# A pairwise-interaction tower: 32 turned items in place of 16, z added in PSUM, field blocks transposed three items ahead

### Which function is being tuned?

```python
# e: 512 samples x 32 fields x 64, one table look-up per field
p = e[:, ROW_IDX]                                  # 496 pairs of fields
q = e[:, COL_IDX]
z = jnp.einsum('bne,hne,bnh->bn', p, kernel, q)    # kernel: 64 x 496 x 64, one matrix for each pair
h = jnp.concatenate([z, dense_ctx], axis=1)        # 512 x 512
h = jnp.maximum(h @ W_top1 + b_top1, 0.0)          # 512 x 512
h = jnp.maximum(h @ W_top2 + b_top2, 0.0)          # 512 x 256
y = h @ W_top3
```

### What was edited?

Every block pair from 6 on now has turned items, 32 in all: two older blocks (four fields) by the two newer blocks (four fields), for 128 samples. The number of groups falls from 112 to 96; items stay at 128. One turned item is put in after some 2.8 groups, and after some 1.7 from group 66 on, where every second one is summed by GpSimd (8 of the 32). TensorE contracts each older block in matmuls of 256 columns in place of 512. `z_turned` has its own buffer, zeroed at the start of GpSimd's work and no longer between the gathers of blocks 9 and 10. In place of transposing it and adding it with VectorE, TensorE adds it into `z_ps` with matmuls against the identity. Blocks 9 to 15 are transposed and copied three items ahead of their first group.

```diff
-S0 = 10
-NJ = 4
-TURNED = [(j, t) for j in range(NJ) for t in range(BT)]
-GROUPS = [(k, j) for k in range(NK) for j in range(k + k % 2) if k not in range(S0, S0 + 4) or j >= NJ]
+OLDER = {6: 2, 8: 4, 10: 4, 12: 4, 14: 2}
+TURNS = [(k, j) for k in OLDER for j in range(0, OLDER[k], 2)]
+TURNED = [(n, t) for n in range(len(TURNS)) for t in range(BT)]
+GROUPS = [(k, j) for k in range(NK) for j in range(k + k % 2) if j >= OLDER.get(k - k % 2, 0)]
...
+POOL_FROM = 66
+due, n = 0, 0
 for g, (k, j) in enumerate(GROUPS):
     ITEMS += [("group", g)]
-    n = (g - FIRST_GROUP[S0 + 3]) // 2
-    if g % 2 == 1 and 0 <= n < len(TURNED):
+    due += 0.6 if g >= POOL_FROM else 0.36
+    ready = n < len(TURNED) and g >= FIRST_GROUP[TURNS[TURNED[n][0]][0] + 1]
+    if not ready:
+        due = min(due, 1)
+    elif due >= 1 and g + 1 not in FIRST_GROUP and g + 2 not in FIRST_GROUP and g < NG - 4:
         ITEMS += [("turned", TURNED[n])]
+        if g >= POOL_FROM and n % 2 == 1:
+            ON_POOL += [TURNED[n]]
+        due, n = due - 1, n + 1
-ON_POOL = [TURNED[n] for n in (4, 6, 8, 10, 11, 13, 15)]
...
-FIRST_ITEM = {k: ITEM["group", FIRST_GROUP[k]] for k in range(4, NK)}
+FIRST_ITEM = {k: ITEM["group", FIRST_GROUP[k]] - (3 if k >= 9 else 0) for k in range(4, NK)}
...
+            nc.gpsimd.memset(z_turned[:], 0.0).then_inc(z_turned_zeroed, 1)
             pool.wait_ge(zeroed, 1)
...
             for n, k in enumerate(GATHERED):
-                if k == S0:
-                    pool.wait_ge(f_transposed, LOOKED_UP[-1] + 1)
-                    nc.gpsimd.memset(z_turned, 0.0).then_inc(z_turned_zeroed, 1)
...
-            def transpose_turned_z():
+            def add_turned_z():
                 pe.wait_ge(turned_on_pool, len(ON_POOL))
                 pe.wait_ge(turned_on_act, len(ON_ACT))
-                slot_free(pe, FILL["turned z", 0])
                 for s in range(2):
                     for t in range(BT):
-                        last = nc.tensor.transpose(t_ps[:, FILL["turned z", 0] % T_SLOTS, s, P * t:P * (t + 1)],
-                                                   z_turned[:, t, s, :], ident[:])
-                last.then_inc(z_transposed, 1)
+                        nc.tensor.matmul(z_ps[:, s, P * t:P * (t + 1)], z_turned[:, t, s, :], ident[:],
+                                         start=False, stop=False)
...
-                for side in range(2):
-                    half = slice(64 * side, 64 * side + 64)
-                    for a in range(0, P, 32):
-                        last = nc.tensor.matmul(t_ps[a:a + 32, FILL["item", i] % T_SLOTS, side, :],
-                                                feat[half, j, P * t + a:P * t + a + 32],
-                                                k_sb[half, at:at + 4, :].rearrange("p c w -> p (c w)"),
-                                                start=True, stop=True, tile_position=(64 * side, a))
+                for b in range(2):
+                    columns = slice(4 * EMBED * b, 4 * EMBED * (b + 1))
+                    for side in range(2):
+                        half = slice(64 * side, 64 * side + 64)
+                        for a in range(0, P, 32):
+                            last = nc.tensor.matmul(t_ps[a:a + 32, FILL["item", i] % T_SLOTS, side, columns],
+                                                    feat[half, j + b, P * t + a:P * t + a + 32],
+                                                    k_sb[half, at + 2 * b:at + 2 * b + 2, :].rearrange("p c w -> p (c w)"),
+                                                    start=True, stop=True, tile_position=(64 * side, a))
...
             for n in (0, 1):
                 sum_h1((0, 1), n)
+            add_turned_z()
             for m in range(m, NG // BATCH_G):
                 sum_batch(m)
-            pe.wait_ge(z_turned_added, 1)
```

More of the change, by code:

```diff
@@ L44 @@
 NT = 2 * NG
-ITEMS = []
+ITEMS, ON_POOL = [], []
+POOL_FROM = 66
+due, n = 0, 0
 for g, (k, j) in enumerate(GROUPS):
     ITEMS += [("group", g)]
-    n = (g - FIRST_GROUP[S0 + 3]) // 2
-    if g % 2 == 1 and 0 <= n < len(TURNED):
+    due += 0.6 if g >= POOL_FROM else 0.36
[3 more added lines that the diff above has]
+    elif due >= 1 and g + 1 not in FIRST_GROUP and g + 2 not in FIRST_GROUP and g < NG - 4:
         ITEMS += [("turned", TURNED[n])]
+        if g >= POOL_FROM and n % 2 == 1:
+            ON_POOL += [TURNED[n]]
+        due, n = due - 1, n + 1
+assert n == len(TURNED), n
 NI = len(ITEMS)
@@ L66 @@
         K_AT[what, at] = sum(4 if w == "turned" else 1 for w, _ in K_AT)
-NP = NG + 4 * NJ
+NP = NG + 4 * len(TURNS)
 CHUNK = 8
@@ L100 @@
     FILLS += [("block", k) for k in range(4, NK) if i == FIRST_ITEM[k]]
-    FILLS += [("turned z", 0)] if i == NI - 1 else []
     FILLS += [("item", i)]
@@ L108, in z_row, with turned_z_row @@
     return 2 * (t // ROUND) + i, 32 * (t % BATCH_T) + t % ROUND // BATCH_T
-def turned_z_row(j, side, f):
-    return 2 + side, 32 * (f // 2) + 32 - 2 * NJ + 2 * j + f % 2
+def turned_z_row(n, side, i, f):
+    return 2 + side, 32 * f + 32 - 2 * len(TURNS) + 2 * n + i
 def tile_pairs(t):
@@ L151, in dlrm_tower @@
         ids_short = sb("ids_short", [P, len(LOOKED_UP), 2, BATCH], I16)
+        z_turned = sb("z_turned", [P, BT, 2, P])
         ident = sb("ident", [P, P])
@@ L165, in dlrm_tower @@
         table = [w1_sb[:, 0:2, :], z_sb[:, 0:2, :], z_sb[:, 2:4, :]]
-        z_turned = rest2[:].rearrange("p i w -> p (i w)").rearrange("p (t s m) -> p t s m", t=BT, s=2)
         rest = [w1_sb[:, 2:4, :], w2_sb[:].rearrange("p (i a) n -> p i (a n)", i=2), rest2]
@@ L207, in dlrm_tower @@
         turned_on_act = sem("turned_on_act")
-        z_transposed = sem("z_transposed")
-        z_turned_added = sem("z_turned_added")
         dense_loaded = sem("dense_loaded")
@@ L231, in h1_at @@
         def h1_at(m):
-            return t_ps[:, FILL[("item", NI - 2) if m < 2 else ("turned z", 0)] % T_SLOTS, m % 2, :]
+            return t_ps[:, FILL["item", NI - 3 + m // 2] % T_SLOTS, m % 2, :]
         def h2_at(m):
@@ L241, in slot_free @@
                 what, n = FILLS[fill - T_SLOTS]
-                if what == "turned z":
-                    eng.wait_ge(z_turned_added, 1)
-                elif what == "item":
+                if what == "item":
                     eng.wait_ge(p_made, n + 1)
@@ L305, in _ @@
             for n, x in enumerate(ON_POOL):
-                j, t = x
+                turn, t = x
                 pool.wait_ge(p_made, ITEM["turned", x] + 1)
@@ L314, in _ @@
                 pool.wait_ge(folded, 5 * (n + 1))
[L315 to L318, removed]
+                _, row = turned_z_row(turn, 0, 0, 0)
+                for s in range(2):
+                    pairs = tile[:, 8 * s:8 * s + 8, :].rearrange("p (i f) e -> p f i e", i=2)
+                    last = nc.gpsimd.tensor_tensor(
+                        z_turned[:, t, s, :].rearrange("p (f m) -> p f m", f=4)[:, :, row:row + 2],
+                        pairs[:, :, :, 0], pairs[:, :, :, 1], ALU.add)
+                last.then_inc(turned_on_pool, 1)
         @block.scalar
@@ L331, in sum_turned @@
                 for s in range(2):
[L332 to L335, removed]
+                    for i in range(2):
+                        for f in range(4):
+                            _, row = turned_z_row(turn, s, i, f)
+                            of = tile[:, 8 * s + 4 * i + f, :]
+                            last = nc.scalar.activation(of, of, ACT.Copy, accum_out=z_turned[:, t, s, row:row + 1])
                 last.then_inc(turned_on_act, 1)
@@ L388, in make_z @@
                     dve.wait_ge(dense_loaded, 16 * NZ)
-                else:
-                    dve.wait_ge(z_turned_added, 1)
                 nc.vector.tensor_tensor(z_sb[:, 2 * n:2 * n + 2, :], z_ps[:], z_sb[:, 2 * n:2 * n + 2, :],
                                         ALU.add).then_inc(z_made, 1)
[L395 to L398, removed]
             def slot_to_multiply(i):
@@ L411, in multiply_turned @@
             def multiply_turned(x):
-                j, t = x
+                turn, t = x
+                k = TURNS[turn][0]
                 i = ITEM["turned", x]
                 slot_to_multiply(i)
[L415 to L421, removed]
+                n = GATHERED.index(k)
+                if t == 0:
+                    dve.wait_ge(gathered[n], 128)
+                    dve.wait_ge(gathered[n + 1], 128)
+                fields = emb[:, n:n + 2, t:t + 1, :].rearrange("p c o w -> p o c w").broadcast_to([P, 4, 2, 2 * EMBED])
+                nc.vector.tensor_tensor(prod[:, i % P_SLOTS, :, :].rearrange("p s (i c w) -> p (s i) c w", i=2, c=2),
+                                        t_ps[:, FILL["item", i] % T_SLOTS, :, :].rearrange(
+                                            "p s (i c w) -> p (s i) c w", i=2, c=2),
                                         fields, ALU.mult).then_inc(p_made, 1)
@@ L436, in _ @@
             for i, (what, n) in enumerate(ITEMS):
```

(39 more changed lines are left out.)

### What did one profiled run look like?

How to read it: one execution, slowest core, us unless ns; L and a number is a source line. 1 busy time by engine, 2 the same in 40 slices (tenths; PEclk the granted TensorE clock), 3 DMA queues, 4 the chain that set the end, 5 groups by cost and what they waited for, 6 DMA issues and landing times.

```text
span 222.0 us, 7326 instructions
## 1 busy us (share of the span) xinstructions
PE 214.0 (96%) x3225; PEld 80.0 (36%) x3225; DVE 172.1 (78%) x170; ACT 51.1 (23%) x312; POOL 126.2 (57%) x152
## 2 busy tenths in 40 slices
PE   7899999999897999999999999999999999999994
PEld 3344433333332333333333333323333333433441
DVE  3998477898686888888889989969999999942111
ACT  3312011110101010011010129967545346000101
POOL 4887777777777877777777775051455554100000
PEclk9699999999999999999999999999999999999999
DMA  5603231514134262626262324303021100000000
GB/s 199 227 18 63 85 119 33 122 34 118 32 96 149 33 209 33 212 33 213 34 209 38 115 28 128 94 3 99 3 94 38 62 3 3 0 3 0 0 0 0
DMA packets 7988, 16.56 MB, mean 75 GB/s; under 512 B 2571, under 2 KB 2703, under 8 KB 7958
## 3 DMA queue, kind: packets, MB, share of 16 engines
q1 hardware_dynamic: 4630, 12.69, 17.4%
q0 software_dynamic: 3328, 3.41, 7.9%
HBM read 16.10 MB, written 0.00 MB: 73 GB/s over the span
## 4 chain that ended last, share of the span: by engine, by line
PE 58%; POOL 22%; ACT 7%; issue 7%; DMA 3%; DVE 1%; DVEq 0%; ACTq 0%
PE t_ps L549 28%; POOL emb L299 22%; PE z_ps L569 14%; ACT prod L334 7%; PE t_ps L603 6%; PE t_ps L531 4%; PE t_ps L623 3%; DMA emb<-tbl,ids_sb 2%; PE t_ps L501 2%; DMA ids_sb<-ids 1%; DVE prod L431 1%; DVE prod L420 1%; PE t_ps L511 0%; DVE prod L452 0%; ACT feat L325 0%
## 5 line engine op out<-in xcount | busy, mean ns | idle before, releaser
L431 DVE TENSOR_TENSOR prod<-t_ps,feat 128x1024 f32<-128x1024 f32 x112 | 132.2, 1218 | 23.6 <-PE t_ps L549 21.6
L299 POOL DMA_INDIRECT emb<-tbl,ids_sb x104 | 101.9, 980 | 32.4 <-issue 31.2
L549 PE MATMUL t_ps<-feat,k_sb 64*32 64x512 f32 x1792 | 110.6, 591 | 0.3 <-DVE prod L431 0.3
L569 PE MATMUL z_ps<-prod,ones_at 64*32 64x512 f32 x896 | 59.5, 589 | 0.0
L549 PEld LDWEIGHTS t_ps<-feat,k_sb 64*32 64x32 f32 x1792 | 32.1, 106 | 57.8 <-issue 45.2
L334 ACT ACTIVATE prod<-prod 128x64 f32<-128x64 f32 x144 | 34.5, 241 | 21.4 <-DVE prod L420 21.4
L312 POOL TENSOR_TENSOR prod<-prod 128x512 f32<-128x512 f32 (+4 forms) x35 | 21.4, 611 | 29.4 <-DVE prod L420 27.3
L325 ACT ACTIVATE feat<-t_ps 128x512 f32<-128x512 f32 x13 | 7.8, 596 | 97.2 <-PE t_ps L501 86.8
L569 PEld LDWEIGHTS z_ps<-prod,ones_at 64*32 64x32 f32 x896 | 17.2, 107 | 30.9 <-issue 26.8
L334 ACT ACTIVATION_READ_ACCUMULATOR prod<-prod 128x1 f32 x144 | 26.9, 187 | 0.0
L420 DVE TENSOR_TENSOR prod<-t_ps,emb 128x1024 f32<-128x1024 f32 x16 | 19.5, 1218 | 0.6 <-PE t_ps L531 0.6
(11 more groups left out here) (46 smaller groups left out, 62.2 us busy)
## 6 DMA issues: line engine op xcount, KB each, us to landing
k_sb<-k_tiles SPq DMA_DIRECT2D x16, 512.0 KB, 4.1
emb<-tbl,ids_sb POOLq DMA_INDIRECT x104, 2.9
z_sb<-short_tables SPq DMA_DIRECT2D x2, 512.0 KB, 4.8
z_sb<-dense_z SPq DMA_DIRECT2D x4, 256.0 KB
w_sb<-w SPq DMA_DIRECT2D x4, 256.0 KB
w_sb<-short_tables SPq DMA_DIRECT2D x1, 512.0 KB, 3.5
w_sb<-w SPq DMA_DIRECT2D x1, 512.0 KB
ids_sb<-ids SPq DMA_DIRECT2D x1, 64.0 KB, 1.9
```

The source lines that it names most:

```text
L299: pool.indirect_dma_start(emb[:, n, t, EMBED * i:EMBED * (i + 1)], None, tables[f], bass.IndirectOffsetOnAxis(ap=ids_sb[:, t, f:f + 1], ax ...
L431: nc.vector.tensor_tensor(prod[:, i % P_SLOTS, :, :], t_ps[:, FILL["item", i] % T_SLOTS, :, :], row_fields, ALU.mult).then_inc(p_made, 1)
L549: last = nc.tensor.matmul(t_ps[a:a + 32, FILL["item", i] % T_SLOTS, side, :], k_sb[at, K_AT["group", g], a:a + 32], feat[at, x, :], start= ...
L569: last = nc.tensor.matmul(z_ps[a:a + 32, i, :], ones_at[half, 31 - at:63 - at], prod[half, ITEM["group", g] % P_SLOTS, side, :], start=(at ...
```

### How long did it take before?

| | |
|---|---|
| median of three runs | 223.22 us (223.09 to 223.39) |
| the profiled execution's own time | 223.85 us |
| its span | 222.0 us |
| busy: TensorE, VectorE, ScalarE, GpSimd | 214.0, 172.1, 51.1, 126.2 us |
| chain that ended last: TensorE, GpSimd, ScalarE, issue | 58%, 22%, 7%, 7% |
| gathers (line 299) | 104, 980 ns each |
| multiplies of VectorE (lines 431 and 420) | 112 and 16, 1218 ns each |
| ScalarE's sums (line 334) in the chain, from 135.66 us | 96 instructions in 11.57 us |
| first head layer (line 603) | 32 instructions, 14.3 us busy |
| granted TensorE clock, mean | 0.992 |

### What happened to the run time?

Run time went up by 5.1%.

The changed kernel takes 234.75 us (median of four, 234.17 to 234.84); the kernel before took 223.16 us beside it. The ratio is 1.0513, 95% interval 1.0493 to 1.0533. The forecast was 224.5 us.

The account below looks back on a forecast made before the run. TensorE was taken to limit the kernel from about 71 us to the head, the gathers before that. Items' end 193.5 + waits 1.5 + z 1.8 + remainder 26.5 gave span 223.3 us, time 224.5 us, range 221.0 to 228.0.

Parts of the forecast that it names:

- TensorE loses 6.9 us of sums, but mostly ahead of data: On TensorE: sixteen groups become turned items, saving 16 x 0.43 = 6.9 us, most of it ahead of data.
- TensorE idles 4.5 us for block 9's gathers, and the first item behind its transposes starts at about 78.5 us: At block 9: last gather issued at 75.3 us, TensorE ready at about 73, idle some 4.5; item 32 starts about 78.5.
- A lowered clock, left out of the sum as a possible extra of one or two: On TensorE after the idle stretch: a lowered clock would add one or two us, not included in the forecast sum.
- 1.5 us for waits on ScalarE, as it gets one turned item each 4.4 us and needs 3.9: Among the items from item 32 on: 1.5 us kept for waits; ScalarE gets an item each 4.4 us, sums take 3.9.
- Moving the transposes three items ahead: At block 9: fewer items between gathers, transposes move from item 40 to 32, which starts at 78.5 us, before at 71.1.
- The z rows added in PSUM, 1.8 us behind the items: Behind the items on TensorE: adding z in PSUM takes 16 passes of 128 columns, about 1.8 us.
- The sum: Whole kernel: items end near 193.5 us, plus 1.5 waits, 1.8 z and 26.5 to the end: span 223.3 us.

### Why was the prediction wrong?

Main cause, outright: the change is slower because ScalarE, working in program order, copies each new block of fields out of PSUM only behind the sums of turned items, and because TensorE now waits for the gathers of block 9 and then runs at half its clock. The changed kernel took 11.6 us more than the kernel before. With only the copies put ahead of the sums it took 5.3 us more; with only block 9's transposes put back by three items, 6.7 us more; with both, 2.0 us more.

**TensorE loses 6.9 us of sums, but mostly ahead of data: right.** Sixteen sums of 0.43 us went. Yet with both faults mended (the copies ahead of the sums, block 9's transposes three items later) the kernel still took 225.2 us against 223.2. TensorE idled 8.0 us for gathers in its trace, 2.4 us in that of the kernel before, so some 5.6 of the 6.9 us only turned into idle time. With half the gathers left out as well this idle time was gone and the kernel took 217.2 us. GpSimd's gathers, one each 1.25 us, eat most of the saving.

**TensorE idles 4.5 us for block 9's gathers, and the first item behind its transposes starts at about 78.5 us: right.** The transposes began at 77.7 us after 4.77 us idle, and the next contraction began at 78.75.

**A lowered clock, left out of the sum as a possible extra of one or two: under-sized.** From 77 to 82 us the granted clock was 0.50, the lower of the two levels (1.2 GHz), after TensorE had idled for 4.77 us. With the waits at blocks 7 and 9 filled by matmuls of zeros the clock there stayed at 1.00 (2.4 GHz), and the kernel took 8.9 us more than the kernel before in place of 11.6, so the clock cost some 2.7 us. A wait for data thus cost more than its length, and the sum should have held that. The Trainium skill, "TensorE: Matmul & The Clock Gate", section "HAM oscillation — how this bites in real kernels", describes the same mechanism, a wait for a DMA that sends the clock down so that the next work starts slow; this trace agrees.

**1.5 us for waits on ScalarE, as it gets one turned item each 4.4 us and needs 3.9: the step that failed.** It compared rates and left out order. ScalarE's load does fit: with all sums done and only the copies moved ahead of them, 6.3 us came back, against 7.4 us when ScalarE left out 15 of the 16 short activations with which it sums a turned item. What doesn't fit is where the copies stand. A block's copy waits for the multiply of the turned item before it and then for 3.93 us of sums (7.75 us for two items at block 10); meanwhile the block keeps one of three PSUM slots, and TensorE stops after two more items. In the trace 5.9 us of TensorE's idle time end with such a copy. So ScalarE's term was some 7.4 us instead of 1.5. The profile before held a sign of it: its chain had 11.57 us of ScalarE's sums just ahead of the copy of block 14, the only block but 15 with turned items before it. I had taken that for a loss on the first turned items alone.

**Moving the transposes three items ahead** was read only as an earlier wait for gathers. For block 9 it was a loss: with these three items taken back alone the kernel took 6.7 us more than the kernel before in place of 11.6. Nor did it hide the copy: block 10 was transposed at 92.0 us and copied at 96.1.

**The z rows added in PSUM, 1.8 us behind the items: right.** They took 1.78 us, and from the end of the items to the end of the span it is 28.3 us, 26.5 before. The 1.02 us of transposes that they replace lay ahead of that point, so the net is 0.8 us.

**The sum:** forecast were 195.0 us for the end of the items and 223.3 us for the span; measured were 204.7 and 233.0. If the two effects may be added, which no run tests, 5.9 of the 9.7 us are ScalarE's term (7.4 less 1.5) and 2.7 the clock. The remaining 1.1 us is hardly more than the uncertainty of these figures, and about as large as a wait at block 14 behind VectorE's first addition of z (0.84 us idle before the transposes at 151.7 us); that this is the cause was argued from the trace and not isolated.

### What carries over to other kernels?

An engine with time to spare still delays whoever needs its next instruction: when it does two jobs, put the short job that others wait for ahead of the long one in its program, and price a new job by what stands behind it, not by its rate. Before taking work from the busiest engine, ask when its data arrive; work removed ahead of a slower supplier only turns into idle time. And a few microseconds of idle time on TensorE can cost more than their length, as here, where the matmuls after 3.4 and 4.8 us of it ran at the lower clock.

### What did the runs show of the hardware?

TensorE, idle for 4.77 us, came back at a granted clock of 0.50: 36 matmuls from 77 to 82 us, where the kernel with filled waits did 70 at 1.00. After 3.38 us idle the clock was 0.50 from 60 to 62 us. After waits of 2.6 us at block 7 and 1.2 to 1.4 us at blocks 8 to 11, in the kernel with both edits, it stayed at 1.00. The length of one idle stretch does not settle it alone: behind the copy of block 10 the clock stayed at 1.00 after 2.14 us idle in the changed kernel, and fell to 0.50 from 96 to 98 us after 1.98 us idle in the profiled execution of the kernel with filled waits. With the waits at blocks 7 and 9 filled by matmuls of bfloat16 zeros the clock was 1.00 from 56 to 88 us.

A turned item in matmuls of 256 columns cost TensorE the same 0.86 us as one in matmuls of 512 columns did, with twice as many instructions (32 in 0.86 us, 27 ns apart).
